# Two row buffers and another order of products in the first stage of a one-layer language model

## The edit

`hbuf` now holds two chunks and takes the place of `xn`: a tile is normalised in place, once it is stored. Gathers wait for the transposes of the chunk two before, and are issued far ahead. Statistics of the next chunk are taken at query tiles 0, 2, 4 and 6 (2, 4, 6 and 8 in the first chunk), and a tile is normalised three products later. The first two transposes of the next chunk come behind products 5 and 7 (6 and 8). Value products 0 and 1 now open a chunk, 2 and 3 close it, with a transpose behind each of the latter. The first chunk's rows are gathered, normalised and split in pairs. All loops over chunks are written out. The values are stored as 1 KB per token in place of eight pieces of 128 bytes; part_b reads them in pieces of 128 bytes in place of 512.

```diff
...
-V_SLOTS = 4
-NORM_BEHIND = (3, 5, 7, 8)
+NORM_BEHIND = 3
...
+def stats_at(n):
+
+    return (2, 4, 6, 8) if n == 0 else (0, 2, 4, 6)
+
+
+def turns_at(n):
+
+    return (6, 8) if n == 0 else (5, 7)
...
-        hbuf = sb("hbuf", [P, TPC, D], F32)
-        xn = sb("xn", [P, TPC, D], F32)
+
+        hbuf = sb("hbuf", [P, 2, TPC, D], F32)
...
-        vt = sb("vt", [P, V_SLOTS, KV_HEADS, HD], F32)
+        vt = sb("vt", [P, TPC, KV_DIM], F32)
...
-                for buf in (xn[:].rearrange("p t d -> p (t d)"), rotation[:].rearrange("p s t -> p (s t)"))
+                for buf in (hbuf[:, 1].rearrange("p t d -> p (t d)"), rotation[:].rearrange("p s t -> p (s t)"))
...
+            def store_v(n, t):
+                sp.wait_ge(v_done, n * TPC + t + 1)
+                sp.dma_start(v_dram[n // QC, :, (n % QC) * TPC + t, :], vt[:, t, :]).then_inc(v_stored[t], 16)
 
             for t in range(TPC):
                 store_h(0, t)
-            with sp.Fori(0, CHUNKS - 1) as n:
-                chunk(n, False)
-            chunk(CHUNKS - 1, True)
-            sp.wait_ge(h_stored, 16 * TILES)
+            for n in range(CHUNKS):
+                for t in range(2):
+                    store_v(n, t)
+                for f in range(QK_TILES):
+                    if n < LAST and f in stats_at(n):
+                        store_h(n + 1, stats_at(n).index(f))
+                    store_rotated(n, f)
+                if n < LAST:
+                    sp.wait_ge(rot_done, (n + 1) * QK_TILES)
+                    sp.dma_start(tab[:], rope[n + 1]).then_inc(tab_loaded, 16)
...
+            def gather(m, t, k):
+                if k == 0 and m == 1:
+                    pool.wait_ge(w_lo_done, DC)
+                if k == 0 and m >= 2:
+                    pool.wait_ge(tr_ready, (m - 2) * TPC + t + 1)
+                if m + k > 0:
+                    pool.wait_ge(gathered[t], 16 * (m * ORDER + k))
+                pass_waits(pool, pool_passed)
+                j = t * ORDER + k
+                nc.gpsimd.indirect_dma_start(
+                    hbuf[:, m % 2, t, :], None, tables[k], bass.IndirectOffsetOnAxis(ap=idx[:, m, j:j + 1], axis=0),
+                    compute_op=ALU.bypass if k == 0 else ALU.add).then_inc(gathered[t], 16)
+
+            for m in range(CHUNKS):
+                for together in ((0, 1), (2, 3)) if m < 2 else (range(TPC),):
+                    for k in range(ORDER):
+                        for t in together:
+                            gather(m, t, k)
+            for t in range(TPC):
+                pool.wait_ge(gathered[t], 16 * CHUNKS * ORDER)
 
...
             def normalise(m, t):
+
                 act.wait_ge(norm_ready, m * TPC + t + 1)
-                if not (isinstance(m, int) and m == 0):
-                    act.wait_ge(tr_ready, m * TPC - TPC + t + 1)
-                nc.scalar.activation(xn[:, t, :], hbuf[:, t, :], ACT.Identity, scale=rstd[:, t % 2:t % 2 + 1],
-                                     bias=shift[:, t % 2:t % 2 + 1]).then_inc(xn_ready, 1)
+                act.wait_ge(h_stored[t], 16 * (m + 1))
+                h = hbuf[:, m % 2, t, :]
+                nc.scalar.activation(h, h, ACT.Identity, scale=rstd[:, t:t + 1], bias=shift[:, t:t + 1]
+                                     ).then_inc(xn_ready, 1)
 
             def x_high(m, t):
-                if not (isinstance(m, int) and m == 0):
-                    act.wait_ge(v_ready, m * TPC - TPC + t + 1)
+                if m > 0 and t < 2:
+                    act.wait_ge(qk_ready, m * QK_TILES)
+                if m > 0 and t >= 2:
+                    act.wait_ge(v_ready, (m - 1) * TPC + t + 1)
                 act.wait_ge(tr_ready, m * TPC + t + 1)
                 nc.scalar.copy(x_hi[:, :, t * P:(t + 1) * P], tr_ps[:, t % 2]).then_inc(x_hi_done, 1)
 
...
             def rot_high(n, f):
-                act.wait_ge(rot_done, n * QK_TILES + f + 1 + AHEAD)
-                act.wait_ge(rot_stored[f % 2], EMPTY + 32 * (n * (QK_TILES // 2) + f // 2))
+                at = n * QK_TILES + f
+                act.wait_ge(rot_done, at + 1)
+                if at >= 2:
+                    act.wait_ge(rot_stored[f % 2], 32 * (at // 2))
...
-            def chunk(n, last):
+            for t in range(0, TPC, 2):
+                for k in range(2):
+                    deviation(0, t + k)
+                    normalise(0, t + k)
+                for k in range(2):
+                    x_high(0, t + k)
+            for n in range(CHUNKS):
                 for f in range(QK_TILES):
+                    if f == QK_TILES - 1 and n < LAST:
+                        x_high(n + 1, 0)
+                        x_high(n + 1, 1)
                     add_bias(n, f)
                     if f >= 1:
                         rot_high(n, f - 1)
-                    if not last and f - 1 in NORM_BEHIND:
-                        normalise(n + 1, NORM_BEHIND.index(f - 1))
-                    if not last and f in NORM_BEHIND:
-                        deviation(n + 1, NORM_BEHIND.index(f))
-                for t in range(TPC):
-                    if not last:
-                        x_high(n + 1, t)
-                    if t == 0:
-                        rot_high(n, QK_TILES - 1)
-
-            for t in range(TPC):
-                deviation(0, t)
-                normalise(0, t)
-            for t in range(TPC):
-                x_high(0, t)
-            with act.Fori(0, CHUNKS - 1) as n:
-                chunk(n, False)
-            chunk(CHUNKS - 1, True)
+                    if n < LAST and f - NORM_BEHIND in stats_at(n):
+                        normalise(n + 1, stats_at(n).index(f - NORM_BEHIND))
+                    if n < LAST and f in stats_at(n):
+                        deviation(n + 1, stats_at(n).index(f))
+                for f in range(QK_TILES, QK_TILES + NORM_BEHIND):
+                    if n < LAST and f - NORM_BEHIND in stats_at(n):
+                        normalise(n + 1, stats_at(n).index(f - NORM_BEHIND))
+                if n < LAST:
+                    x_high(n + 1, 2)
+                rot_high(n, QK_TILES - 1)
+                if n < LAST:
+                    x_high(n + 1, 3)
 
...
                 nc.vector.tensor_scalar(var[:], mv[:, 1:2], EPS, None, ALU.add).then_inc(var_ready, 1)
                 dve.wait_ge(std_ready, at + 1)
-                if not (isinstance(m, int) and m == 0 and t < 2):
-                    dve.wait_ge(xn_ready, at - 1)
-                step.do(nc.vector.reciprocal(rstd[:, t % 2:t % 2 + 1], std[:]))
-                nc.vector.tensor_scalar(shift[:, t % 2:t % 2 + 1], mv[:, 0:1], rstd[:, t % 2:t % 2 + 1], -1.0,
-                                               ALU.mult, ALU.mult).then_inc(norm_ready, 1)
+                if at >= TPC:
...
             def values(n, t):
                 dve.wait_ge(v_ready, n * TPC + t + 1)
-                dve.wait_ge(v_stored[t], EMPTY + 16 * n)
-                by_head = lambda a: a.rearrange("p (h w) -> p h w", w=HD)
-                nc.vector.tensor_tensor(vt[:, t], by_head(v_ps[:, t % 2, 0:KV_DIM]), by_head(bv[:]), ALU.add
-                                        ).then_inc(v_done, 1)
-
...
+            for n in range(CHUNKS):
+                values(n, 0)
+                values(n, 1)
                 for f in range(QK_TILES):
+                    if f == QK_TILES - 1 and n < LAST:
+                        x_low(n + 1, 0)
+                        x_low(n + 1, 1)
                     rotate(n, f)
                     if f >= 1:
                         rot_low(n, f - 1)
-                    if f in NORM_BEHIND and not last:
-                        layer_norm(n + 1, NORM_BEHIND.index(f))
-                for t in range(TPC):
-                    values(n, t)
-                    if not last:
-                        x_low(n + 1, t)
-                    if t == 0:
-                        rot_low(n, QK_TILES - 1)
-
-            for t in range(TPC):
-                layer_norm(0, t)
-            for t in range(TPC):
-                x_low(0, t)
...
             def transpose(m, t):
                 at = m * TPC + t
                 pe.wait_ge(xn_ready, at + 1)
-                if not (isinstance(m, int) and m == 0 and t < 2):
+                if at >= 2:
                     pe.wait_ge(x_lo_done, at - 1)
                 for c in range(DC):
-                    mm = nc.tensor.transpose(tr_ps[:, t % 2, c, :], xn[:, t, c * P:(c + 1) * P], ident[:])
+                    mm = nc.tensor.transpose(tr_ps[:, t % 2, c, :], hbuf[:, m % 2, t, c * P:(c + 1) * P],
+                                             ident[:])
                 mm.then_inc(tr_ready, 1)
 
-            def chunk(n, last):
-                pe.wait_ge(x_lo_done, (n + 1) * TPC)
+            def queries_keys(n, f):
+                at = n * QK_TILES + f
+                if f == 0:
+                    pe.wait_ge(x_lo_done, (n + 1) * TPC)
+                if at >= 2:
+                    pe.wait_ge(qf_done, at - 1)
```

(158 more changed lines are left out.)

56 lines of the change are left out of this document (15 added, 41 removed).

## The program it belongs to

```python
h = b + sum(Wt[k][x[..., k]] for k in range(4))           # 4096 tokens, D = 1024, four table rows each
xn = (h - mean(h)) / sqrt(var(h) + 1e-5)
qkv = xn @ w_qkv.T + b_qkv                                # 1024 -> 1024 (q) + 256 (k) + 256 (v)
q, k = rope(q), rope(k)                                   # pairs (2i, 2i+1) turned by the position
h = h + softmax(causal(q k^T / sqrt(32))) v @ w_o.T + b_o # 32 query heads, 8 key-value heads
h = h + ffn(layernorm(h))                                 # one 1024 x 1024 product with folded update
```

## Baseline

| | before |
|---|---|
| time, median of 3 | 3659.36 us (3659.25 to 3662.17) |
| the profiled execution's own time | 3663.12 us |
| its span | 3661.3 us |
| mean granted TensorE clock | 0.968 |
| PE, PEld busy | 94%, 65% |
| DVE, ACT, POOL busy | 62%, 39%, 61% |

### Profiler output for the unedited kernel

How to read it: one execution, slowest core, us unless ns; L and a number is a source line. 1 busy time by engine, 2 the same in 40 slices (tenths; PEclk the granted TensorE clock), 3 DMA queues, 4 the chain that set the end, 5 groups by cost and what they waited for, 6 DMA issues and landing times. The chain is left out here.

```text
span 3661.3 us, 63504 instructions
## 1 busy us (share of the span) xinstructions
PE 3428.2 (94%) x25088; PEld 2380.1 (65%) x25088; DVE 2269.7 (62%) x3912; ACT 1413.6 (39%) x1660; POOL 2237.4 (61%) x1037
## 2 busy tenths in 40 slices
PE   2988888989999999999999999999997699999999
PEld 1777777855666666666666666666663278888887
DVE  3665666667777777777677777777771444444443
ACT  2222222214555555555555555555555200010010
POOL 5322222018899889989998998999898022222222
PEclk9999999979999999999999999999999699999999
DMA  8887777341221222122112212211210634443432
GB/s 247 209 197 199 195 189 195 93 91 35 58 54 38 56 54 51 39 61 52 41 47 58 50 39 60 54 49 39 63 31 9 215 69 93 91 94 94 92 92 63
DMA packets 249954, 325.52 MB, mean 89 GB/s; under 512 B 64090, under 2 KB 157914, under 8 KB 249730
## 3 DMA queue, kind: packets, MB, share of 16 engines
q1 hardware_dynamic: 231298, 255.29, 26.8%
q0 software_dynamic: 18432, 67.12, 8.3%
HBM read 223.74 MB, written 97.52 MB: 88 GB/s over the span
## 5 line engine op out<-in xcount | busy, mean ns | idle before, releaser
L721 DVE TENSOR_REDUCE mpart<-mx_ps 128x1 f32<-128x512 f32 (+3 forms) x2560 | 1432.6, 605 | 520.0 <-PE mx_ps L774 339.1
L690 ACT ACTIVATE probs<-st_ps 128x1024 f32<-128x1024 f32 (+1 forms) x1152 | 1063.6, 974 | 854.4 <-PE st_ps L805 623.4
L771 PE MATMUL mx_ps<-k_max,qs 96*128 96x512 f32 (+3 forms) x2560 | 908.6, 417 | 18.0 <-POOL masks L639 15.1
L805 PE MATMUL st_ps<-qs,k_score 98*128 98x512 f32 (+1 forms) x2304 | 723.7, 409 | 0.2
L664 POOL TENSOR_TENSOR sums<-probs 128x1024 f32<-128x1024 f32 x256 | 609.6, 2381 | 160.8 <-ACT probs L690 160.7
L771 PEld LDWEIGHTS mx_ps<-k_max,qs 96*128 96x128 f32 x2560 | 467.9, 195 | 295.3 <-DVE mpart L721 188.6
L666 POOL TENSOR_TENSOR sums<-sums,probs 128x1024 f32<-128x1024 f32 x256 | 608.6, 2377 | 26.0 <-ACT probs L690 7.3
L823 PE MATMUL od_ps<-probs,vs 128*32 128x256 f32 (+1 forms) x9216 | 592.8, 375 | 0.0
L672 POOL TENSOR_TENSOR sums<-sums,probs 128x1024 f32<-128x1024 f32 (+1 forms) x256 | 538.7, 2104 | 20.4 <-ACT probs L690 0.4
L805 PEld LDWEIGHTS st_ps<-qs,k_score 98*128 98x128 f32 x2304 | 422.0, 194 | 72.9 <-ACT probs L690 11.9
L1037 POOL TENSOR_TENSOR h<-h,bb 128x1024 f32<-128x1024 f32 x32 | 105.1, 3285 | 542.7 <-DVE xn_c L1135 542.7
(11 more groups left out here) (105 smaller groups left out, 4014.4 us busy)
## 6 DMA issues: line engine op xcount, KB each, us to landing
qs<-q_hi_scratch SPq DMA_DIRECT2D x128, 256.0 KB, 4.5
h_scratch<-hbuf SPq DMA_DIRECT2D x32, 512.0 KB, 3.5
q_hi_scratch<-rot_hi SPq DMA_DIRECT2D x64, 256.0 KB
q_lo_scratch<-rot_lo SPq DMA_DIRECT2D x64, 256.0 KB
qs<-q_lo_scratch SPq DMA_DIRECT2D x64, 256.0 KB, 5.6
o_scratch<-od_sb SPq DMA_DIRECT2D x128, 128.0 KB
o_in<-o_scratch SPq DMA_DIRECT2D x32, 512.0 KB, 4.4
o_in<-recip_scratch SPq DMA_DIRECT2D x128, 128.0 KB, 7.8
```

What stands on the lines that cost most here:

```text
L690: nc.scalar.activation(probs[:, n % SLOTS, half, :, lo:QW], st_ps[:, half, :, lo:QW], ACT.Exp, scale=float(HD) ** -0.5).then_inc(exp_done, 1)
L721: nc.vector.tensor_reduce(mpart[:, h * TPC + t, kc:kc + 1], mx_ps[:, e % MAX_BANKS, 0:w], AX, ALU.max).then_inc(max_done, 1)
L771: mm = nc.tensor.matmul(out, qs[c][0:K_ROWS, h, t * P:(t + 1) * P], k_max[0:K_ROWS, kc * CT:kc * CT + w], start=True, stop=not diagonal)
L805: mm = nc.tensor.matmul(out[:, :, lo:QW], k_score[0:M_ROW + 2, kt * P:(kt + 1) * P], qs[c // 2][0:M_ROW + 2, h:h + 2, at + lo:at + QW], st ...
```

## On the chip

The kernel now needs 1.8% less time.

| | before | after |
|---|---|---|
| time, median | 3660.77 us (3659.25 to 3664.34, 4 runs) | 3593.94 us (3589.97 to 3597.51, 4 runs) |
| span of the profiled execution | 3661.3 us | 3590.5 us |
| end of part_a's products | 743.6 us | 673.3 us |
| from there to the end | 2917.7 us | 2917.2 us |

The ratio is 0.9817 (95% interval 0.9805 to 0.983): 67 us faster. All of it lies in part_a; that the attention now reads its values in pieces of 128 bytes changes nothing that can be seen behind it.

A forecast was written before the change was run, and what follows sets the result against it. TensorE was taken to bound part_a. Gains of 40 (boundaries), 28 (clock), 20 (rotated stores) and 15 us (start) sum to 103, less 13 for store waits: net 90, so 3569 us, range 3538 to 3606.

The forecast's parts named there:

- Work in front of the splits takes the boundary waits away, 40 us: Chunk boundaries in part_a: transposes and value products placed there remove nearly all 43.8 us of TensorE's waits, saving 40 us.
- The gathers spread and the smaller count of pieces bring 20 of the 35.4 us: TensorE's wait on ScalarE's bias copy in part_a: stores of rotated tiles land sooner, saving 20 of 35.4 us.
- 13 us back for store waits: Deduction from the 103 us sum: DMA store waits, now also ahead of the normalisation in place, cost 13 us.
- With the gaps gone some 28 us of low clock come back: Seven chunk boundaries in part_a: 5 us lost per chunk to TensorE's lower clock behind idle gaps; 28 of 35 return.
- Pairs save 15 us at the start: Start of part_a: pairs, with two value products inside, save about 15 of 26.8 us before the first product.
- net of 90 us: Whole kernel: gains of 103 us less 13 us given back for store waits leave 90 us saved.

The follow-up runs named there:

- the old start: The changed kernel with chunk 0's gathers issued four tiles at a time, its rows normalised into the second buffer, chunk 1's gathers behind its transposes and stores: 3594.12 us.

## Looking back

### Why the range held, and which steps were wrong

(part_a works through eight chunks of 512 tokens, counted from 0; a boundary is where two chunks meet. A rotated tile is a query or key tile behind its rotation.)

**The main cause of the gain is the form of the value stores.** With them alone changed from eight pieces of 128 bytes to one of 1 KB for each token row, the kernel before took 3617.0 us: 45.5 us of the change's 67. In one middle chunk the four stores that close it had held SyncE's queue for 30.13 us, while the gathers of the next chunk kept the DMA full, and the first rotated tile of the next chunk was stored only behind them. With large pieces the four were issued within 7.46 us. ScalarE's longest wait for such a store fell from 12.4 to 3.9 us, TensorE's 35.4 us on the bias copy to none, and the query products at half pace (0.43 us from one start to the next in place of 0.23) from 35.2 us of the trace to 2.5. The Trainium skill, page "Perfetto Trace Analysis", section "DMA Instruction — HWDGE (DVE, Sync)", says that the profiled span of such an issue lasts until all its descriptors have been generated and the sequencer is free for the next one; the trace agrees, in that the issue of one store of 1,024 pieces took up to 18.3 us in that chunk, and of one of 128 pieces 0.33. The count alone does not make it long: with no gathers beside them 1,024 pieces took 0.46 us.

**At least 25 us of it are the place in the queue, and it is the issue that counts.** With the small pieces kept and the four stores issued one by one, once the gathers were through, an issue took 0.46 us, and the kernel before fell by 25 us. The 18 us that this leaves to the kernel with large pieces stand in the trace as longer boundary waits (5.5 us) and more work at the lower clock (13.6 us). One late store in four met the next gathers again there, landed after 12 us in place of 3 and held up VectorE, which splits the rows; that this is the whole of it was not shown by a run. And with the small pieces put back into the changed kernel (3626.5 us), the chunks beside gathers took 81.5 to 82.0 us in place of 73, but the one after the last gather 69.6 as before: small pieces stall nothing there. It was not plain bandwidth: beside the gathers the small pieces took 9.0% of the DMA, 1,124 packets of about 125 bytes for the gathers' 1,126 of about 3.7 KB. Nor did the large stores land sooner (13.8 to 17.9 us after their issue); only SyncE was free at once for what stood behind them. The Trainium skill, page "DMA: Bandwidth & Descriptors", section "Specifications", asks for at least 512 bytes for full line rate. The new stores of 1 KB are above that, and the attention's reads of 128 bytes are below it, but these cost nothing that shows (2917.7 and 2917.2 us behind part_a). They are as many pieces as the old stores had (64,090 packets under 512 bytes on both pages), but they are spread over 2 ms, at a DMA share of 0.20 and with no gathers beside them.

**"Work in front of the splits takes the boundary waits away, 40 us": right in mechanism.** TensorE's waits for the low parts at the boundaries fell from 43.8 to 2.4 us; 9.2 us came back behind the first query product as waits for rows normalised late. From chunk 2 on, where TensorE is the only bound, the change takes 421.3 us where the kernel with large value stores alone takes 458.8. Of these 37.5 us, 5.8 are the two value products that the changed order has already done at that point, so that 31.7 are won. But it took two parts together. Large stores with the early statistics and two buffers, products in the old order: 3615.5 us. Large stores with the new order and one buffer: 3617.5 us. Either adds nothing to the 3617.0 of the stores alone; both together give 23 us more. The new order alone leaves TensorE waiting for rows that are normalised and split late (16.5 and 19.0 us). The early statistics and two buffers alone leave 2.4 us ahead of each chunk, and what they win from chunk 2 on (439.3 us in place of 458.8) they had lost by its start (257.7 us in place of 238.2).

**"The gathers spread and the smaller count of pieces bring 20 of the 35.4 us": half wrong in its reason, and too small.** The count of pieces was the right thing to name, but I took the DMA's share of 0.79 as a contention of transfers. It was the issue that held the queue, and all 35.4 us went in the run with the large stores alone, whose gathers were not spread. In the change 15.7 us are back, in waits of 3.4 us and less, in part behind gathers that now run all the time; "13 us back for store waits" was meant to hold that. The net of the two terms, 7 us, was 19.7 in the trace.

**"With the gaps gone some 28 us of low clock come back": right in kind, too large, and not at the boundaries alone.** I had counted 35 us lost, from all the time at the lower level, idle time included. Between its first query product and the end of part_a TensorE was busy at that level for 60.0 us in the kernel before and for 21.1 in the changed one, all of that in chunks 0 and 1. Work there goes at half pace (0.44 us in place of 0.23 for a query matmul, 0.22 in place of 0.12 for a value matmul), so about 30 us had been lost and about 19 came back. With the large stores alone, every boundary wait still there, 19.7 us of such work were left, as little as in the change. Of the query products at half pace, 25.2 of 35.2 us had stood behind the six waits in the middle of a chunk.

**"Pairs save 15 us at the start": wrong.** The first query product came at 85.3 us in place of 79.6, with two value products (5.8 us) done before it: by equal work nothing was saved. Two tiles in flight in place of four bring tiles 0 and 1 to VectorE at 42.8 us, 10 us earlier, but tile 2 only at 70.3, as each of its four gathers waits for the one before. The timelines of VectorE and then of ScalarE in the changed kernel show it:

```profile
42.78 1.26 DVE L297 TENSOR_TENSOR hbuf<-hbuf,tokb 128x1024 f32<-128x1024 f32 x1 [7.67 <-DMA hbuf<-in_tok_table,idx_all]
...
70.33 1.22 DVE L297 TENSOR_TENSOR hbuf<-hbuf,tokb 128x1024 f32<-128x1024 f32 x1 [12.40 <-DMA hbuf<-in_tok_table,idx_all]
```

```profile
50.73 1.24 ACT L230 ACTIVATE hbuf<-hbuf,shift,rstd 128x1024 f32<-128x1024 f32 x1 [3.12 <-DMA h_scratch<-hbuf]
...
78.02 1.24 ACT L230 ACTIVATE hbuf<-hbuf,shift,rstd 128x1024 f32<-128x1024 f32 x1 [4.22 <-DMA h_scratch<-hbuf]
```

Then each tile waits for its own store before it is normalised in place, 4.22 us here, and 16.6 us in all when four tiles are gathered at once (first query product at 91.0 us). With four gathers and the first rows normalised into the second buffer it came at 81.1 us. Two buffers also let the gathers of chunks 1, 2 and 3 run without a pause up to 224 us, and in that time the stores wait: chunk 2 starts at 252.1 us, where the kernel with the value stores alone changed has it at 238.2. By equal work (less 5.8 us) the first two chunks so cost 8.1 us, and the 23 us beyond the value stores are the 31.7 less these. Neither four gathers at a time nor the old start changed the total (3591.4 and 3594.1 us): what came sooner in one chunk was missing in the next.

The net of 90 us was 23 too high. That the time still fell into the range is in part luck, as the misses had both signs. Too good were the start (15 us that did not come), the boundaries (40 us for 32, the rows normalised late counted in) and the clock (28 us for 19); too bad were the stores of the rotated tiles (7 us for 19.7). With the measured sizes the sum is 71 us, as the two traces have it (70.8; the medians differ by 67).

### What to carry to other kernels

Read the timeline of the queue that issues the DMAs before putting a late store down to bandwidth: an issue of 5 us and more among issues of 0.4 us is a queue that is blocked, and everything behind it in program order is late. Store in long pieces, or issue the many-piece transfers where nothing urgent stands behind them and no gather runs beside them. And try the parts of a change one by one and in pairs: here, on top of the long pieces, the other two were worth nothing singly and 23 us together.

### What the runs showed of the hardware

The issue of the same store of 1,024 pieces of 128 bytes took 0.45 to 0.50 us once the gathers were through, and up to 24.4 us beside them (30 to 37 us for four); the issue of another tensor's store right behind took 7.2 us once and 2.1 to 2.2 in five other chunks. The issue of a store of 128 pieces of 1 KB took 0.33 to 0.68 us beside the same gathers, though these stores landed only 13.8 to 17.9 us later. While both queues had work, from 335 to 355 us, they moved as many packets as each other (1,126 of the gathers, 1,124 of the stores), whatever their sizes. Reading the values in pieces of 128 bytes in place of 512 made no difference to the attention.
